# Graph attention block: u's parts in one piece, one z pair on VectorE, q in rows of 2 KB, x's first stores ahead of q's

**Trace summary.** The page is one execution under the profiler, slowest core; times in us unless marked ns, Lnnn a source line. Parts: engine busy times, 40 slices in busy tenths (PEclk is TensorE's granted clock), DMA queues, the critical chain, the costliest instruction groups (busy, mean ns, idle before and its releaser), DMA issues.

```text
span 372.4 us, 9533 instructions; the slowest of 8 cores (367.7 to 372.4 us)
## 1 busy us (share of the span) xinstructions
PE 338.1 (91%) x3729; PEld 285.1 (77%) x3729; DVE 288.3 (77%) x662; ACT 315.0 (85%) x563; POOL 298.2 (80%) x255
## 2 busy tenths in 40 slices
PE   6643289999989999999999999999999899999995
PEld 2312268887888888888888888888888788898994
DVE  4996058889887988889898989888888788878511
ACT  3671289999998999999999999999998999979723
POOL 3444098898998999898999999999999899977701
PEclk9896769999999999999999999999999999999999
DMA  5316746474846668474758485676748181232131
GB/s 126 115 43 197 171 77 166 68 128 127 150 132 108 187 79 218 73 175 107 132 128 145 141 124 176 92 208 79 206 78 176 18 147 27 49 80 29 33 59 56
DMA packets 29134, 43.12 MB, mean 116 GB/s; under 512 B 3232, under 2 KB 21024, under 8 KB 29088
## 3 DMA queue, kind: packets, MB, share of 16 engines
q0 software_dynamic: 4320, 15.73, 29.8%
q1 hardware_dynamic: 24624, 26.68, 24.5%
q10 hardware_dynamic: 144, 0.09, 0.1%
HBM read 16.40 MB, written 26.08 MB: 114 GB/s over the span
## 4 chain that ended last, share of the span: by engine, by line
PE 63%; DMA 14%; DVE 7%; ACT 6%; SPq 5%; issue 3%; POOL 2%; ACTq 0%; DVEq 0%; POOLq 0%
PE zpsums L391 20%; PE energy L360 11%; PE zpsums L387 7%; PE zpsums L389 7%; PE zpsums L388 7%; SPq L313 5%; DMA q_sta<-q_kept 4%; DMA q_kept<-q_parts 3%; DMA out_y<-hid 3%; DVE energy L584 3%; PE bank_a L454 3%; DMA out_y<-act_t 2%; ACT wide L804 2%; PE bank_a L446 2%; PE bank_b L438 1%
## 5 line engine op out<-in xcount | busy, mean ns | idle before, releaser
L584 DVE TENSOR_SCALAR_CACHE_REDUCE energy<-energy,nbeta 128x1024 f32<-128x1024 f32 x126 | 161.7, 1284 | 35.4 <-PE energy L360 35.4
L998 POOL TENSOR_TENSOR prob_pair<-wide,prob_pair 128x1024 bf16<-128x1024 f32 x75 | 159.4, 2138 | 10.6 <-ACT prob_pair L816 7.8
L387 PE MATMUL zpsums<-ut_hi,prob_pair 128*128 128x129 f16 x595 | 108.9, 222 | 3.4 <-issue 3.4
L388 PE MATMUL zpsums<-ut_lo,prob_pair 128*128 128x129 bf16 x595 | 108.9, 219 | 0.0
L389 PE MATMUL zpsums<-ut_hi,prob_pair 128*128 128x129 f16 x595 | 108.9, 220 | 0.0
L391 PE MATMUL zpsums<-ut,prob 128*128 128x129 f32 x762 | 108.3, 277 | 0.0
L391 PEld LDWEIGHTS zpsums<-ut,prob 128*128 128x128 f32 x762 | 100.5, 191 | 9.9
L360 PE MATMUL energy<-q_mov,q_sta 128*128 128x512 f16 x252 | 77.3, 391 | 19.8 <-DMA q_sta<-q_kept 8.1
L804 ACT ACTIVATE wide<-energy,nbias_up 128x1024 f32<-128x1024 f32 x75 | 83.5, 1113 | 8.5 <-DVE nbias_up L589 8.0
L816 ACT ACTIVATE prob_pair<-wide 128x1024 f16<-128x1024 f32 x60 | 63.6, 1061 | 0.1
L387 PEld LDWEIGHTS zpsums<-ut_hi,prob_pair 128*128 128x128 f16 x595 | 57.9, 97 | 6.6 <-issue 4.8
(11 more groups left out here) (169 smaller groups left out, 515.7 us busy)
## 6 DMA issues: line engine op xcount, KB each, us to landing
x_sb<-in_x SPq DMA_DIRECT2D x15, 512.0 KB, 5.7
out_y<-x_sb SPq DMA_DIRECT2D x15, 512.0 KB, 6.3
out_y<-hid POOLq DMA_DIRECT2D x15, 512.0 KB, 5.9
out_y<-act_t POOLq DMA_DIRECT2D x15, 512.0 KB, 6.4
q_mov<-q_kept SPq DMA_DIRECT2D x60, 64.0 KB, 4.4
q_sta<-q_kept SPq DMA_DIRECT2D x60, 64.0 KB, 3.9
q_kept<-q_parts SPq DMA_DIRECT2D x15, 128.0 KB, 2.6
x_sb<-in_x SPq DMA_DIRECT2D x2, 256.0 KB, 3.7
```

What stands on the lines that cost most here:

```text
L387: pe.matmul(z, hi, ut_hi[:, b % 2, n, :], start=(n == first), stop=False)
L388: pe.matmul(z, hi, ut_lo[:, b % 2, n, :], start=False, stop=False)
L584: lowest = dve.tensor_scalar(e_block(b, k)[:, :], e_block(b, k)[:, :], nbeta[:, :], None, ALU.mult, ALU.min, accum_out=nbias[:, k:k + 1])
L998: pool.tensor_tensor(prob_lo(b, n), wide[:, n, :], prob_hi(b, n), ALU.subtract).then_inc(pool_lo_done, 1)
```

**Timings so far.**

| | before |
|---|---|
| measured, median of 3 runs | 374.58 us (372.19 to 375.07) |
| profiled execution, its own time | 374.17 us |
| span of its slowest core | 372.4 us |
| busy: PE, PEld, DVE, ACT, POOL | 338.1, 285.1, 288.3, 315.0, 298.2 us |
| idle of ACT before hid L810, for the add of hid | 13.4 us |
| granted clock of TensorE, 20 to 50 us | 0.75 |
| granted clock of TensorE, 46 to 50 and 50 to 54 us | 0.50 and 0.71 |
| granted clock of TensorE, 70 to 340 us | 1.00 |

**Task.**

```python
h = relu(layernorm(x))                       # hid
energy = (wq h)^T (wq h)                     # 1024 x 1024 per batch
attn = softmax(energy, axis=-1)
attn = attn / (1e-9 + attn.sum(axis=1))      # column sums
x_r = (wv h + bv) @ attn
t = wt (h - x_r) + bt                        # then batch norm
out = x + h + relu(t)
```

**Modification.** Six things are done in one change. u's high and low parts (ut_hi, ut_lo) are made in one call per batch, and every `attend` of a later batch begins with the f32 blocks 5 to 7. The pair of z blocks 2 and 3 is scaled on VectorE. q is stored to DRAM in four stores and comes back in five loads with rows of 2 KB, where it was one store and eight loads of 512-byte pieces. The stores of x of batches 0 and 1 stand ahead of the first q in SyncE's queue. POOL issues the add of hid of batch 0 after `low_hidden(1)`. The order of work of all engines in a batch is changed.

```diff
 SyncE
-                sp.dma_start(kept.rearrange("j d a n -> (j d) a n"), q_parts[:, b % 2, :, :]).then_inc(q_stored, 16)
+                for j in range(4):
+                    sp.dma_start(kept[:, :, j, :].rearrange("a d n -> d a n"),
+                                 q_parts[j * D:(j + 1) * D, b % 2, :, :]).then_inc(q_stored, 16)
...
-                for tile, parts in ((q_mov, (0, 0, 1, 1)), (q_sta, (0, 1, 0, 1))):
-                    for group, part in enumerate(parts):
-                        sp.dma_start(tile[group * D:(group + 1) * D, b % 2, :].rearrange("d (j n) -> d j n", j=4),
-                                     kept[:, :, part, :].rearrange("j d n -> d j n")).then_inc(q_moved, 16)
+                both = kept.rearrange("a d j n -> (a d) (j n)")
+                for tile, group, rows in ((q_mov, 0, slice(0, 2 * D)), (q_mov, 2, slice(0, 2 * D)),
+                                          (q_sta, 0, slice(0, 2 * D)), (q_sta, 2, slice(D, 2 * D)),
+                                          (q_sta, 3, slice(0, D))):
...
+            sp.wait_ge(x_in[1], 16)
+            copy_x(0)
+            copy_x(1)
             for c in range(B + 1):
                 if has(c + 1):
                     move_q(c + 1)
-                if c == 0:
-                    copy_x(0)
-                    copy_x(1)
 TensorE, a batch
                 attend(c - 1, 0)
-                attend(c - 1, 1)
                 energies(c, 2)
                 if has(c + 1):
                     project_q(c + 1)
+                attend(c - 1, 1)
+                energies(c, 3)
+                attend(c - 1, 2)
+                energies(c, 4)
                 if has(c - 2):
                     transform(c - 2, 1)
-                energies(c, 3)
-                attend(c - 1, 2)
                 project_u(c, 0)
-                energies(c, 4)
+                energies(c, 5)
                 attend(c - 1, 3)
-                energies(c, 5)
+                energies(c, 6)
                 attend(c - 1, 4)
-                energies(c, 6)
+                energies(c, 7)
                 transform(c - 1, 0)
+                attend(c - 1, 5)
                 project_u(c, 1)
-                energies(c, 7)
-                attend(c - 1, 5)
                 attend(c - 1, 6)
 VectorE
+            def scale_z(b, m):
...
+                dve.tensor_tensor(zt[:, b % 2, m:m + 2, :], z, inv_den[:, pair, :, :].to_broadcast([P, 2, P]),
+                                  ALU.mult).then_inc(dve_zt_done, 1)
...
+                invert_rowsum(c - 1, 1)
                 if has(c + 2):
                     both_stats(c + 2)
-                invert_rowsum(c - 1, 1)
-                if has(c - 2):
-                    low_ut(c - 1, 0)
                 row_max(c, 0)
                 if has(c - 2):
-                    low_ut(c - 1, 1)
+                    low_ut(c - 1)
 ScalarE
-                    high_ut(c - 1, 1)
+                    high_ut(c - 1)
...
-                scale_z(c - 1, 2)
...
-                high_ut(c, 0)
 POOL
             layer_norm(1)
             low_hidden(1)
+            add_hidden(0)
...
             scale_u(0, 0)
             layer_norm(2)
-            add_hidden(0)
             add_hidden(1)
```

More of the change, by code:

```diff
@@ L48, in gnn_block @@
     SPLIT = 5
-    PARTS = 2
     QUARTER = N // 4
@@ L84, in gnn_block @@
         q_parts = sb("q_parts", [P, 2, 2, QUARTER], F16)
-        q_kept = nc.dram_tensor("q_kept", [2, 4, D, 2, QUARTER], F16, kind="Internal").ap()
+        q_kept = nc.dram_tensor("q_kept", [2, 2, D, 4, QUARTER], F16, kind="Internal").ap()
         q_sta = sb("q_sta", [P, 2, N], F16)
@@ L200, in gnn_block @@
         relu_done = sem("relu_done")
-        zt_done = sem("zt_done")
+        last_zt_done = sem("last_zt_done")
+        act_zt_done = sem("act_zt_done")
+        dve_zt_done = sem("dve_zt_done")
         setup_act = sem("setup_act")
@@ L231, in split, with attend_order @@
             return b > 0 and n < SPLIT
[L233 to L243, removed]
+        def attend_order(b):
+            return [*range(SPLIT, T), *range(SPLIT)] if b else list(range(T))
         def soft_eps(b):
@@ L268, in lo_written, with zt_written @@
             return pool_lo_done, SPLIT * (b - 1) + n + 1
+        def zt_written(b, m):
+            by_dve, by_act = (2,), (0, 4, 6)
+            if m in by_dve:
+                return dve_zt_done, len(by_dve) * b + by_dve.index(m) + 1
+            return act_zt_done, len(by_act) * b + by_act.index(m) + 1
         def halves(g):
@@ L305, in move_q @@
                 if b >= 3:
-                    sp.wait_ge(q_moved, 8 * 16 * (b - 2))
-                sp.dma_start(kept.rearrange("j d a n -> (j d) a n"), q_parts[:, b % 2, :, :]).then_inc(q_stored, 16)
+                    sp.wait_ge(q_moved, 5 * 16 * (b - 2))
+                for j in range(4):
+                    sp.dma_start(kept[:, :, j, :].rearrange("a d n -> d a n"),
+                                 q_parts[j * D:(j + 1) * D, b % 2, :, :]).then_inc(q_stored, 16)
                 if b >= 3:
                     sp.wait_ge(energy_done, T * (b - 1))
-                sp.wait_ge(q_stored, 16 * b)
-                for tile, parts in ((q_mov, (0, 0, 1, 1)), (q_sta, (0, 1, 0, 1))):
-                    for group, part in enumerate(parts):
-                        sp.dma_start(tile[group * D:(group + 1) * D, b % 2, :].rearrange("d (j n) -> d j n", j=4),
-                                     kept[:, :, part, :].rearrange("j d n -> d j n")).then_inc(q_moved, 16)
+                sp.wait_ge(q_stored, 4 * 16 * b)
+                both = kept.rearrange("a d j n -> (a d) (j n)")
+                for tile, group, rows in ((q_mov, 0, slice(0, 2 * D)), (q_mov, 2, slice(0, 2 * D)),
+                                          (q_sta, 0, slice(0, 2 * D)), (q_sta, 2, slice(D, 2 * D)),
+                                          (q_sta, 3, slice(0, D))):
+                    part = both[rows, :]
+                    sp.dma_start(tile[group * D:group * D + part.shape[0], b % 2, :], part).then_inc(q_moved, 16)
             def copy_x(b):
@@ L350, in energies @@
                 if b and k == 0:
-                    pe.wait_ge(q_moved, 8 * 16 * b)
+                    pe.wait_ge(q_moved, 5 * 16 * b)
                 elif k == 0:
@@ L366, in attend @@
                 if m % 2 == 0 and (m >= 4 or b > 0):
-                    pe.wait_ge(zt_done, T * b + m - 2)
+                    pe.wait_ge(*(zt_written(b, m - 4) if m >= 4 else zt_written(b - 1, m + 4)))
                 elif m == 0:
                     pe.wait_ge(prob_done, T - 2)
-                z, order = z_block(b, m), attend_order(b, m)
+                z, order = z_block(b, m), attend_order(b)
                 first, last = order[0], order[-1]
                 for n in order:
-                    if m == 0 and n == 0:
-                        pe.wait_ge(ut_done, 2 * b + 1)
+                    if (b, m, n) == (0, 0, 0):
+                        pe.wait_ge(ut_done, 1)
                     elif m == 0 and n == (SPLIT if b else HB):
@@ L380, in attend @@
                     if split(b, n):
-                        if m == 0 and n % HB == 0:
-                            pe.wait_ge(ut_hi_done, PARTS * (b - 1) + n // HB + 1)
-                            pe.wait_ge(ut_lo_done, PARTS * (b - 1) + n // HB + 1)
+                        if (m, n) == (0, 0):
+                            pe.wait_ge(ut_hi_done, b)
+                            pe.wait_ge(ut_lo_done, b)
                         if m == 0:
@@ L450, in add_zt @@
             def add_zt(b, blocks, t):
-                pe.wait_ge(zt_done, T * b + blocks[-1] + 1)
+                if blocks[0] < T - 2 or b < LAST:
+                    for m in blocks[0::2]:
+                        pe.wait_ge(*zt_written(b, m))
+                else:
+                    pe.wait_ge(last_zt_done, 2)
                 for j, m in enumerate(blocks):
@@ L604, in invert_colsum @@
                 dve.reciprocal(inv_den[:, pair, :, :], den[:, pair, :, :]).then_inc(inv_den_done, 1)
+            def scale_z(b, m):
+                pair = m // 2 % 2
+                dve.wait_ge(inv_den_done, HB * b + m // 2 + 1)
+                if b >= 2:
+                    dve.wait_ge(t_done, 2 * (b - 2) + 2)
+                z = zpsum[pair][:, 0:2 * W].rearrange("p (a w) -> p a w", w=W)[:, :, 0:P]
+                dve.tensor_tensor(zt[:, b % 2, m:m + 2, :], z, inv_den[:, pair, :, :].to_broadcast([P, 2, P]),
+                                  ALU.mult).then_inc(dve_zt_done, 1)
             def invert_rowsum(b, g):
@@ L626, in add_c, with low_ut @@
                                          ALU.mult, ALU.add).then_inc(u_raw_done, 1)
[L628 to L632, removed]
+            def low_ut(b):
+                dve.wait_ge(ut_hi_done, b)
+                dve.scalar_tensor_tensor(ut_lo[:, b % 2, :, :], ut[:, b % 2, 0:SPLIT, :], 2.0 ** SHIFT,
```

(62 more changed lines are left out.)

**Estimate beforehand.** TensorE was taken to bound the kernel from about 50 us on. Start waits 10 us, slow clock 2 us and steady gaps and q waits 2 us sum to 14 us: 374.6 becomes about 360.5 us, between 356 and 366.

**Outcome.** Run time went up by 0.65%.

| | before | after |
|---|---|---|
| median of 20 runs each | 373.94 us | 377.23 us |
| ratio after / before, 95% interval | | 1.0065 (1.0042 to 1.0089) |
| profiled execution, its own time | 374.17 us | 375.98 us |
| span of its slowest core | 372.4 us (core 0) | 374.2 us (core 5) |
| busy: PE, PEld, DVE, ACT, POOL | 338.1, 285.1, 288.3, 315.0, 298.2 us | 340.3, 285.8, 287.4, 305.4, 298.0 us |

The medians hold slow executions too, at a lower granted clock or over 1.5% above the fastest; the ratio leaves them out and is the number to go by. The kernel is 0.65% slower, where 3.8% faster was forecast (360.5 against 374.6 us).

A forecast was written before the change was run, and what follows sets the result against it.

The forecast's parts named there:

- TensorE's wait for a late exponential (7.63 us): At the start, TensorE waits 7.63 us for a softmax behind x's late store and the add of hid; all would go.
- Its wait for ut (1.52 us): At the start, TensorE waits 1.52 us for ut; all would go, since POOL no longer queues behind the add of hid.
- The first wait for q: At the start, TensorE waits 6.43 us for q; five loads for eight give back 1 or 2 us, less three more stores.
- The range allowed for the early copies slowing the loads of x: At the start, early copies contending with x's loads could hold POOL and eat some of the 7.63 us.
- Part of the slow clock: One idle stretch in place of two spares part of the slow clock from 46 to 54 us, an estimated 2 us.
- 2 us come from the steady stretch: From 50 to 340 us, 2 of the 5.1 us that TensorE waits for split products and q would be saved.
- u's parts are ready in time: In each batch, earlier energies of blocks 6 and 7 should have u's parts ready in time although made whole.
- ScalarE is not the bound: In each batch, ScalarE sheds one scaled pair and one small ut_hi call, but this does not set the time.
- The strongest way to the other side: u's low part late for the first attend block: 1.2 us in 14 batches, costing 17 us, leaving 378 us; slower: 0.03.

**Why the prediction was wrong.**

The main cause of the result: a gain of 9.7 us at the start is more than given back by 12.1 us in the batches, and the largest part of that is a wait that the new order made. act_t, which takes relu's result, has room for one batch only. `transform(c - 2, 1)` and the store of act_t behind it moved later by 2.4 us, the next relu that overwrites act_t did not: 4.9 us are left from the store's issue to that relu, where it was 7.3, and the copy lands in a median of 6.0 us. Per core ScalarE waits 14 to 21 us for the store (0 to 1.6 before). Behind the relu ScalarE still has the last exponential, hid, hid_hi and ut_hi to make, and VectorE ut_lo; so TensorE's stall ahead of the split products, which need ut_hi and ut_lo, is 8.5 to 13.4 us (3.0 to 4.4 before). With a second act_t, which changes no order, the wait goes, the stall falls to 3.1 to 6.6 us, and the time is 370.05 us: from 1.0065 of the kernel before to 0.9925, 5.2 us. The same second act_t in the kernel before with the new start gives 363.58 us against 363.78: it repairs that wait and does nothing else that these runs can tell.

Point by point:

- **TensorE's wait for a late exponential (7.63 us) goes with the early copies: right.** hid starts at 30.82 and not 44.14 us. The first add of hid lands at 24.9 to 26.4 us in the changed kernel, where about 30 was forecast. The change of the start alone ran in 363.78 us, ratio 0.9741 (0.9703 to 0.9778).
- **Its wait for ut (1.52 us) goes: right.** It is no longer in TensorE's timeline.
- **The first wait for q shrinks by 1 or 2 us: wrong.** It was 6.43 us before and is 6.85 after; over the cores it is 3.7 to 6.5 and 4.2 to 7.5 us. The prediction counted issues only. With the start alone, one store of q as before, 4.5 us pass from the store to the first load in place of 1.7, while the add of hid runs beside it. The range allowed for the early copies slowing the loads of x; it was q's store that came late.
- **Part of the slow clock is spared, 2 us: about right.** The granted clock was 0.50 and 0.71 from 46 to 54 us; after, it is 0.50 and 0.54 from 30 to 38 us and 1.00 from 38 on. One slow stretch is gone. With the start changed alone, TensorE reaches its 350th matmul 9.4 us earlier (72.5 and 63.1 us, mean of the 8 cores); counted from 20 us on, 7.8 us of that are less idle time and 1.5 us shorter busy time for the same work. So of the 12 us forecast for the start, 9.7 came, and what fell short is the idle part: 10 us forecast, some 8 found, because the wait for q grew.
- **2 us come from the steady stretch, and u's parts are ready in time: the step that failed.** The prediction took gaps from rows of the old order, held that the new one would only close them, and put no term for waits that the new order could make. TensorE's idle time from 50 to 330 us rose from 4.1 to 12.9 us per core. Against the kernel with the start changed alone, the slowest core's span is 12.0 us longer (374.2 and 362.2 us), and 10.0 of them are idle time of TensorE. The prediction said that ScalarE is not the bound; but its program order is a chain that TensorE hangs on. In one batch a wait of 1.54 us there became one of 1.25 us on TensorE.
- **The strongest way to the other side was u's late low part, 1.2 us in each of 14 batches: the place was right, the cause only in part.** The stall is where it said, ahead of the first split product, 0.8 us in each of 13 batches. That the 378 us it gave are near the measured time is luck: its 17 us of stall were 10.4. And with u in two pieces again the changed kernel took 376.59 us, ratio 1.0093: no gain while relu waits. With two act_t and q split earlier, the same edit took the time from 368.23 to 366.76 us: 1.5 us by the times, 3.2 us (0.85%) by the ratios to the kernel before on the chip of each run.
- **q's new transfer.** With it alone undone, the changed kernel took 383.61 us, 1.9% more. With the old pieces the store of act_t landed in 6.8 us for 6.0, and relu, which waits for that store, waited longer (17.5 to 27.2 us per core). So the new transfer helps, in part by shortening the wait that the new order made; 4.2 of the 7 us stand as TensorE's idle time between 50 and 330 us, and whether it helps without that wait was not tried.

The 12.1 us by parts, each with the ones before it undone: relu's wait 5.2 us, the split of q behind the fourth row maximum 1.9 us (370.05 to 368.23 us with the split moved ahead of it), u in one piece 1.5 to 3.2 us. The rest stays open: 1.8 us by the ratios (0.9790 against 0.9741, whose intervals overlap), 3.2 us by the times of one chip (366.76 against 363.58 us). The last two parts together are some 5 us; how they share it is not shown, because the runs were made on two chips. z's pair on VectorE was not tried alone. The parts hold in this order of undoing; undoing the one piece of u by itself gained nothing.

Moving the transform and the store ahead again, with one act_t, took relu's wait to at most 0.3 us and yet made the kernel 396.02 us. That shows that the distance from the store to the relu makes the wait, and that the store can't be moved at will: it then met q's stores, which landed in 4.2 us for 1.7, TensorE waited 10.8 to 18.4 us per core for q, and POOL waited 24.6 us for the relu on the slowest core. Which of these costs how much is open.

**What to carry to other kernels.**

When an order of work is changed, write down for each buffer the time from its copy's issue to its next writer, and compare it with the copy's landing time; here 7.3 us had to cover 6.4 us, and 2.4 us less made the wait. An engine's idle time that ends on a copy matters even where its busy share fell, if its next instructions feed the bound engine. When several changes are timed as one, time the independent one alone first: the start by itself gave 2.6%, more than any kernel with the new order.

**What the hardware showed that was not expected.**

The low part of ut's fifth block, 128x129, takes VectorE 1.15 us when POOL's hid_lo runs beside it, and 0.28 us when POOL is idle. VectorE's and POOL's timelines of before:

```profile
210.81 1.15 DVE L631 SCALAR_TENSOR_TENSOR ut_lo<-ut,ut_hi 128x129 bf16<-128x129 f32 x1
```
```profile
210.66 2.33 POOL L972 TENSOR_TENSOR hid_lo<-hid,hid_hi 128x512 f16<-128x512 f32 x2 [0.38 <-ACT hid_hi L810]
```
```profile
333.99 0.28 DVE L631 SCALAR_TENSOR_TENSOR ut_lo<-ut,ut_hi 128x129 bf16<-128x129 f32 x1
```

The two hid_lo calls take some 1.17 us each, so the small instruction ended 0.1 to 0.2 us behind the first of them. The Trainium skill, "SBUF — State Buffer", section "Who interferes with whom", says that a VectorE instruction with two SBUF inputs contends with a GpSimd instruction that reads SBUF, and calls the shared port pair an exclusive lock; the trace agrees. After, the one call for all five blocks (128x645) takes 0.82 to 1.76 us on core 5, 1.27 on the mean, where the two pieces took 0.67 and 1.00 us on the mean before. So joining them saves 0.4 us a batch on VectorE, and a piece's length depends on when it meets POOL.

A copy's landing time changes with the order of work around it: q's stores of 32 KB took a median of 1.7 us in the changed kernel, 2.7 us with q split earlier, and 4.2 us where the store of act_t leaves beside them.
